# Three transformer layers and a rotation: ScalarE loads the exponential's table behind the third q/k eviction instead of in front of the first

## What was changed

In ScalarE's slot, the call that loads the exponential's table moves from in front of the first eviction of q and k to behind the third one. The fourth eviction, the squares and the evictions of v follow it. Nothing else is changed.

```diff
--- before.py
+++ after.py
@@ -835,8 +835,6 @@
                 if turns:
                     R_x(d, 0, nxt)
                     R_x(d, 1, nxt)
-                if p is not None:
-                    load_table(p, 0, ACT.Exp)
                 if nxt is not None:
                     if p is None:
                         act.wait_ge(w_lo, NCH)
@@ -850,6 +848,9 @@
                     R_y(d)
                 if nxt is not None:
                     A_qkv(nxt, 2)
+                if p is not None:
+                    load_table(p, 0, ACT.Exp)
+                if nxt is not None:
                     A_qkv(nxt, 3)
                     if eps(nxt) is not None:
                         A_square(nxt)
```

## The computation

```python
# one layer (16 heads of 18 channels), for each sequence
xn  = ln(x) * (1 + sc_msa) + sh_msa
q, k, v = split(xn @ w_qkv + b_qkv)          # q, k layer-normed per head in layers 1 and 3
o   = softmax(q @ k.T * 18 ** -0.5) @ v
x   = x + g_msa * (o @ w_proj + b_proj)
xn2 = ln(x) * (1 + sc_mlp) + sh_mlp
x   = x + g_mlp * (gelu(xn2 @ w1 + b1) @ w2 + b2)
# behind the third layer
z   = x @ U                                   # U: 288 x 64
x   = x + (z @ expm(A(cond)) - z) @ U.T
```

## Where the time went without the edit

| what | value |
|---|---|
| median of 3 runs | 4482.74 us (4481.85 to 4483.5) |
| profiled execution, its own time | 4479.91 us |
| span of the profiled execution | 4478.2 us |
| TensorE multiplications (PE) busy | 4131.2 us, 92% |
| TensorE weight loads (PEld) busy | 3534.8 us, 79% |
| VectorE (DVE) busy | 3626.3 us, 81% |
| ScalarE (ACT) busy | 2290.5 us, 51% |
| GpSimd (POOL) busy | 1113.3 us, 25% |
| table loads of ScalarE | 192, of 1.283 us each |

### One profiled run, no edit

How to read it: one execution, slowest core, us unless ns; L and a number is a source line. 1 busy time by engine, 2 the same in 40 slices (tenths; PEclk the granted TensorE clock), 3 DMA queues, 4 the chain that set the end, 5 groups by cost and what they waited for, 6 DMA issues and landing times. The chain is left out here.

```text
span 4478.2 us, 124730 instructions
## 1 busy us (share of the span) xinstructions
PE 4131.2 (92%) x46329; PEld 3534.8 (79%) x46329; DVE 3626.3 (81%) x7651; ACT 2290.5 (51%) x3893; POOL 1113.3 (25%) x2051
## 2 busy tenths in 40 slices
PE   6764899999999999999999999999999999999998
PEld 4653788888888887888888888877888888888886
DVE  5775888988889897777777777789888888888885
ACT  1212555555555555555555555555555555555553
POOL 1002222222222232322222222223222222222222
PEclk7576999999999999999999999999999999999999
DMA  3101111011110111111111110111110111010110
GB/s 81 23 1 56 31 28 32 25 32 29 30 32 25 32 42 51 38 28 32 27 30 32 28 32 25 32 44 54 27 28 26 28 26 30 24 33 22 33 26 22
DMA packets 124773, 142.33 MB, mean 32 GB/s; under 512 B 16974, under 2 KB 120308, under 8 KB 124640
## 3 DMA queue, kind: packets, MB, share of 16 engines
q1 hardware_dynamic: 124496, 140.27, 12.0%
q10 hardware_dynamic: 144, 0.22, 0.0%
HBM read 111.40 MB, written 29.06 MB: 31 GB/s over the span
## 5 line engine op out<-in xcount | busy, mean ns | idle before, releaser
L1024 DVE TENSOR_REDUCE mx<-S 128x4 f32<-128x1024 f32 x768 | 903.1, 1217 | 167.5 <-PE S L1266 160.1
L759 ACT ACTIVATE pT<-S 128x1024 f32<-128x1024 f32 x768 | 745.5, 1023 | 368.6 <-PE S L1294 368.6
L707 ACT ACTIVATE hf<-M 128x512 f32<-128x512 f32 (+1 forms) x480 | 266.6, 556 | 738.3 <-DVE hl L1015 387.4
L621 POOL TENSOR_SCALAR hh<-hf 128x512 fp32r<-128x512 f32 (+1 forms) x480 | 280.7, 585 | 833.2 <-ACT hf L707 785.4
L1294 PE MATMUL S<-qT,kT 32*128 32x256 f32 x9216 | 424.1, 295 | 17.7 <-ACT pT L759 14.7
L1307 PE MATMUL A<-pT,V 128*32 128x256 f32 x6144 | 412.0, 386 | 25.3 <-ACT pT L759 25.3
L1294 PEld LDWEIGHTS S<-qT,kT 32*128 32x128 f32 x9216 | 327.6, 184 | 88.7 <-issue 46.9
L1201 PE MATMUL A<-wqkv_hi,xh 128*128 128x288 f32 x1152 | 282.6, 327 | 108.2 <-DVE x L1071 90.3
L1346 PE MATMUL M<-xh,w_hi 128*128 128x256 f32 x1728 | 364.6, 292 | 1.2 <-POOL xh L595 1.2
L1385 PE MATMUL M<-w_lo,hh 128*128 128x288 f32 x1728 | 352.6, 303 | 0.0
L1346 PE MATMUL M<-xh,w_lo 128*128 128x256 f32 x1728 | 344.5, 280 | 0.0
(11 more groups left out here) (246 smaller groups left out, 9786.3 us busy)
## 6 DMA issues: line engine op xcount, KB each, us to landing
mid<-xbo SPq DMA_DIRECT2D x64, 288.0 KB, 4.0
xld<-mid SPq DMA_DIRECT2D x64, 288.0 KB, 3.8
xa<-mid SPq DMA_DIRECT2D x64, 288.0 KB, 3.6
gA<-gates SPq DMA_DIRECT2D x96, 144.0 KB, 3.4
gM<-gates SPq DMA_DIRECT2D x96, 144.0 KB, 3.7
xld<-in_x_dram SPq DMA_DIRECT2D x32, 288.0 KB, 3.9
xa<-in_x_dram SPq DMA_DIRECT2D x32, 288.0 KB, 3.5
out_dram<-xbo SPq DMA_DIRECT2D x32, 288.0 KB, 2.2
```

Source lines behind the costliest of these rows:

```text
L621: pool.tensor_scalar(hh[:, 2 * f:2 * f + m, :].rearrange("p m c -> p (m c)"), hf[:, f % 3, 0:m * T], 1.0, 0.0, ALU.mult, ALU.add).then_inc ...
L707: act.activation(hf[:, f % 3, 0:c], MBANK[f % 2][:, 0:c], gelu(n)).then_inc(s["m_hf"], 1)
L759: act.activation(pT[:, g % 2, 2 * h:2 * h + 2, :], S[:, 2 * h:2 * h + 2, :], ACT.Exp, scale=float(HD) ** -0.5).then_inc(s["a_ex"], 1)
L1024: dve.tensor_reduce(mx[:, p, :, :], S[:, r:r + 2, :].rearrange("p a (t k) -> p a t k", t=NT), AX.X, ALU.max).then_inc(s["a_mx"], 1)
```

## Expected

TensorE, busy 92% of the span, was taken to set the pace. Nothing from the first two layers and 15 to 17 us from the third summed to 16 us less: 4467 us, between 4462 and 4476.

## On the chip

New time over old: 0.9963, so close to no change.

| | before | after |
|---|---|---|
| median (lowest to highest, runs) | 4482.84 us (4480.25 to 4483.5, 6 runs) | 4466.04 us (4464.59 to 4466.34, 6 runs) |
| ratio, 95% interval | | 0.9963 [0.995, 0.9976] |
| profiled execution, its own time | 4479.91 us | 4465.83 us |
| its span | 4478.2 us | 4464.1 us |

The change takes 16.8 us off. In the trace of after, the products of `tokens` are L1202 (L1201 before), and the other lines behind the change also count one more.

The account below looks back on a forecast made before the run.

Parts of the forecast that it names:

- Nothing from the first two layers: Slots of layers 1 and 2: the load was free before, with 0.27 us idle left, so moving it gains nothing.
- The size in the third layer: TensorE's third q/k product, third layer: 28 waits go, 17 us by weight loads or 15 us by multiplications.
- The load is absorbed in its new place: Ahead of the fourth eviction: 1.48 us of load fit into 2.23 us of ScalarE idle time, 0.75 us to spare.
- The gain is passed on by VectorE: VectorE's maxima wait for TensorE's last scores in the slot, so they should move up and pass the gain on.
- The strongest way to no gain: VectorE, 81% busy, sets the slot through TensorE's attention-residual wait (about 0.9 us, third layer); time stays 4483 us (within 0.2%: 0.16).

## Review

### Why the prediction was right

A slot is one step of the software pipeline; its length is read from the distance between two neighbouring runs of one operation that comes once in it.

**The main cause, shown.** ScalarE's load of the exponential's table (1.28 us; with the small activation that calls for it, 1.42 us from the copy ahead to the eviction) stood in front of the first eviction of q and k. In the third layer the rotation's first two copies end just ahead of the load, so the eviction came too late, and TensorE, which needs that PSUM bank for its third product, waited 0.54 us a slot, 28 times. With the load behind the third eviction the wait is gone, a slot takes 43.38 us instead of 44.00, and 28 times 0.62 is 17.4 us; the median fell by 16.8, from 4482.84 to 4466.04 us, ratio 0.9963 [0.995, 0.9976]. Moving the load in the third layer alone gave 4465.37 us beside 4483.79 for the kernel before; moving it in the other two alone gave 4482.99.

**Nothing from the first two layers: right.** The argument was that there the load ends before TensorE delivers the first q, 0.27 us early. Their slots keep 40.3 us. The real margin is wider than the 0.27 us: with three small copies (1.28 us) added behind the load in its old place, the first eviction started 0.92 us later in a slot of the first layer, and the slots still took 40.3 us. What counts is the time at which TensorE wants the bank back, and the eviction then still ended 0.48 us ahead of it.

**The size in the third layer: right in one of its two readings.** The prediction read the wait twice: from the weight loads' idle time less the gap that stays, 0.79 - 0.17 = 0.62 us a slot, or 17 us; and from the multiplications' own wait, 0.54 us a slot, or 15 us. It took 16 us, between the two. The first reading is the good one: the spacing of the slots gives 0.62 us, and the weight load ahead of the third product, before and then after, keeps a gap of 0.17 us:

```profile
3738.95 0.30 PEld L1201 LDWEIGHTS A<-wqkv_hi,xh 128*128 128x128 f32 x2 [0.78 <-ACT qk L728]
```

```profile
3733.62 0.30 PEld L1202 LDWEIGHTS A<-wqkv_hi,xh 128*128 128x128 f32 x2 [0.17 <-issue]
```

The time forecast, 4467 us, came within 1 us of 4466.04. That is closer than the working can claim: the slots give 17.4 us, and the kernels with the load behind the first eviction in the third layer came out 16.8, 18.4 and 18.9 us faster. One detail was misread: all 28 waits lie in the third layer, and not all but one.

**The load is absorbed in its new place: right.** The forecast was 0.75 us to spare out of 2.23 us of idle time; the gap that is left ahead of the fourth eviction is 0.72 us, and no wait for an eviction is left. But the place is not special. With the load directly behind the first eviction the kernel took 4464.92 us, the same within the intervals.

**The gain is passed on by VectorE: right.** The strongest way to no gain was that VectorE's own work sets the slot, so that TensorE's wait for the attention residual would grow. That wait was 28.5 us before and is 28.7 us after, 29 times. VectorE waits less instead, because TensorE's last scores of the slot come sooner for it: over the third layer its wait for scores fell from 103.6 to 86.2 us, 17.4 us less.

VectorE's waits in one slot of the third layer, before and then after (us in total, times, longest):

```profile
DVE mx L1024 <- PE S L1266: 3.6, 2, 2.9
```

```profile
DVE mx L1025 <- PE S L1267: 3.0, 2, 2.3
```

The longest one fell by 0.6 us. It still has 2.3 us, so by these rows VectorE leaves room for a larger gain at this point; no run tested one.

**Not foreseen.** The two profiled spans differ by 14.1 us, not by 17.4: up to the end of the second layer the profile of after lost 3.3 us, 1.6 of them in the first slot with the second layer's weights (43.33 us before, 44.91 after) and 1.0 three slots later. In that first slot TensorE's granted clock was 0.51 from 1684 to 1687 us, where before it was 1.00 (windows of before, then after):

```profile
1684.00:1687.00 3.00, 3.00 (x25) 3.00 (x24) 2.90 (x5) 0.84 (x3) 0.00 (x0) 1.00 0.24 80
```

```profile
1684.00:1687.00 3.00, 3.00 (x15) 3.00 (x14) 2.89 (x4) 0.39 (x1) 0.00 (x0) 0.51 0.29 59
```

This is not an effect of the moved load. Six kernels were profiled once each. The slot took 43.33 us in the profile of before, but 44.8 to 44.9 us in the other five, those two included in which the load had its old place there; the one three slots later took 45.7 us in the profile of after alone and 44.7 in the other five. So the dip does not follow the place of the load, and the profile of before happened to be without it. What sets it off stays open.

### What to carry to other kernels

An operation in front of an eviction costs what it adds beyond the moment at which the next user wants the buffer back, and not what it adds to the engine's own line: 1.28 us more was free in two layers and cost 1.30 us a slot in the third, before what the lower clock added. So look in each stage for who waits for the eviction, and put a table load behind the one whose bank is wanted first; here the place directly behind it and the place two evictions later did equally well. Small gains and losses are best read from the distance of one operation between neighbouring slots, which here repeats to a few hundredths of a microsecond, while whole spans carry clock dips of about 1.5 us each.

### What the runs showed of the hardware

The load occupies ScalarE for 1.28 us. The copy ahead of it in a slot of the third layer, before the change:

```profile
3736.71 0.38 ACT L776 ACTIVATE xf<-M 96x256 f32<-96x256 f32 x1 [0.69 <-PE M L1399]
```

From its end (3737.09 us) to the start of the eviction behind the load and its small activation (3738.51 us) it is 1.42 us. The Trainium skill, in the page "ScalarE: Activation LUTs", section "What ACT_TABLE_LOAD costs", gives about 1283 ns for the load and about 1380 ns of drain, 2.66 us for every switch. The first figure agrees with the rows; the sum does not. By an estimate from the page's 2.66 us, TensorE's wait in the third layer would have been over 1 us longer than the 0.54 us measured.

A wait of 1.84 us on TensorE, with three small copies (1.28 us) added behind the load in its old place, was followed in 16 of 28 slots by a stretch at half the clock (granted 0.50, which is 1.2 GHz of 2.4), worth 1.4 or 2.9 us; the wait of 0.54 us in the same place never was, in 28 slots of 44.0 to 44.2 us at a granted clock of 1.00. So the added 1.28 us cost 64.5 / 28 = 2.3 us a slot of that layer (4548.3 us beside 4483.79): 1.30 us of wait in each, and nothing, 1.4 or 2.9 us of lower clock on top, in slots of the same work. The Trainium skill, in the page "TensorE: Matmul & The Clock Gate", Part 1, says of the slow products at a kernel's start that their number varies from run to run. No reading here is of the start; in mid-kernel a dip varied in a like way: the slot with the new weights took 43.33 us in one profile and 44.8 to 44.9 in five.
